# Decoder layer on one core: inverse norms of keys and queries ahead of path logits and values in VectorE's order

## The edit

Only the order of VectorE's instructions in the input stage changes. Blocks 2 and 3 of `unit_length` go ahead of the path logits, block 4 goes right behind them, block 5 takes the place behind the first values, and blocks 6 and 7 stay at the end.

```diff
                 if what == "pw":
-                    unit_length(0)
-                    unit_length(1)
+                    for i in range(4):
+                        unit_length(i)
 
                     filled(dve, ("pw", 0, 0))
...
                     dve.tensor_tensor(pwx[:, :, :], pwx[:, :, :], pws[:, :, 0:1].broadcast_to((P, TT, 3)),
                                       ALU.subtract).then_inc(logits, 1)
+                    unit_length(4)
                     continue
...
                     if n == 0:
-                        unit_length(2)
+                        unit_length(5)
...
-            for i in range(3, 2 * NBK):
+            for i in range(6, 2 * NBK):
                 unit_length(i)
```

## The computation

```python
def _l2norm(x, eps=1e-12):
    n = jnp.sqrt(jnp.sum(x * x, axis=-1, keepdims=True))
    return x / jnp.maximum(n, eps)

k = _l2norm(x @ Wk)
v = x @ Wv
q = _l2norm(x @ Wq)
r_fast = jax.nn.sigmoid(x @ Waf + baf)
r_slow = jax.nn.sigmoid(x @ Was + bas)
...
importance = jax.nn.sigmoid(jax.nn.gelu(x @ ir_w1 + ir_b1, approximate=False) @ ir_w2 + ir_b2)
path_w = jax.nn.softmax(x @ pw_w + pw_b, axis=-1)
neural_update = jax.nn.gelu(v @ nm_w1 + nm_b1, approximate=False) @ nm_w2 + nm_b2
...
_, outs = jax.lax.scan(step, init, xs)   # 64 steps over k, v, q, alphas, importance, path_w, neural_update
```

## Baseline

| | |
|---|---|
| time, median of 3 runs | 1292.11 us (1291.72 to 1292.63) |
| the profiled execution's own time | 1296.01 us |
| span of the profiled execution | 1294.3 us |
| PE, DVE, ACT, POOL busy | 84%, 61%, 44%, 48% |
| DVE busy in 62.00 to 71.50 us | 0.89 us |
| DVE busy in 71.50 to 83.00 us | 8.40 us |
| DVE busy in 83.00 to 120.00 us | 36.06 us of 37.00 |
| granted TensorE clock in 83 to 120 us, and in 120 to 140 us | 0.86, 0.59 |

### Its profile

One profiled execution on the slowest core, in us unless ns is written; L12 is line 12 of the kernel. 1 busy time (PEld: TensorE's weight loads), 2 busy tenths in 40 slices (PEclk: granted clock), 3 DMA queues, 4 the chain that ended last, 5 costly groups with the idle time before them and its releaser, 6 DMA issues. The chain is left out here.

```text
span 1294.3 us, 30617 instructions
## 1 busy us (share of the span) xinstructions
PE 1086.6 (84%) x11120; PEld 810.7 (63%) x11120; DVE 794.5 (61%) x1782; ACT 572.4 (44%) x1693; POOL 616.1 (48%) x819
## 2 busy tenths in 40 slices
PE   5993778879885559999999999999718999999993
PEld 3451556667662446666666666666607888888883
DVE  1367665555547647787787787777665454444445
ACT  1441111211110148888888888888612222222222
POOL 2232976677307037777778778777566000000000
PEclk8986675768556759999999999999959999999997
DMA  3000000000002060000000000000620000000001
GB/s 98 1 1 1 2 2 2 3 2 3 2 2 69 1 148 25 17 24 16 16 24 16 16 24 16 18 22 1 72 27 1 1 1 1 1 0 0 1 1 65
DMA packets 58062, 24.02 MB, mean 19 GB/s; under 512 B 39169, under 2 KB 57921, under 8 KB 57985
## 3 DMA queue, kind: packets, MB, share of 16 engines
q1 hardware_dynamic: 57984, 22.96, 8.0%
HBM read 16.66 MB, written 2.10 MB: 14 GB/s over the span
## 5 line engine op out<-in xcount | busy, mean ns | idle before, releaser
L1377 POOL TENSOR_TENSOR E<-E,RI 128x512 f32<-128x512 f32 x256 | 263.5, 1039 | 100.9 <-DVE RI L1442 100.5
L1296 PE MATMUL psU<-AT,Z 128*64 128x256 f32 x1024 | 138.6, 391 | 6.8 <-DVE x L1438 6.0
L1947 DVE TENSOR_TENSOR up_early<-up_early,e 128x512 f32<-128x512 f32 (+1 forms) x68 | 46.8, 688 | 155.6 <-PE e L1861 147.4
L1914 ACT ACTIVATE up_early<-e 128x512 f32<-128x512 f32 (+1 forms) x68 | 40.6, 598 | 214.6 <-PE e L1861 214.6
L1469 POOL MEMSET ln3eps<- 128x1 f32 x1 | 0.1, 98 | 276.8 <-POOLq L1837 276.8
L1307 DVE COPY AT<-psA 128x512 f32<-128x512 f32 x128 | 88.5, 692 | 60.4 <-PE psA L1283 58.3
L1877 PE MATMUL e<-down_parts,HH 128*128 128x256 f32 (+1 forms) x544 | 108.9, 283 | 0.7 <-DVE HL L1926 0.7
L1861 PE MATMUL e<-XTH,UH 128*128 128x512 f32 (+1 forms) x256 | 101.1, 395 | 1.7 <-PEq L1616 1.6
L1861 PE MATMUL e<-XTH,UL 128*128 128x512 f32 (+1 forms) x256 | 100.3, 392 | 0.0
L1861 PE MATMUL e<-XTL,UH 128*128 128x512 f32 (+1 forms) x256 | 99.7, 389 | 0.0
L1283 PEld LDWEIGHTS psA<-ident,E 64*128 64x128 f32 x2048 | 73.6, 139 | 33.0 <-issue 22.9
(11 more groups left out here) (336 smaller groups left out, 3292.1 us busy)
## 6 DMA issues: line engine op xcount, KB each, us to landing
x_tok<-in_x_dram SPq DMA_DIRECT2D x2, 2048.0 KB, 8.4
XX<-x SPq DMA_DIRECT2D x64, 64.0 KB, 2.0
CC<-in_ctx_dram SPq DMA_DIRECT2D x64, 64.0 KB, 2.2
up_late<-in_L_ffn_w_up_dram SPq DMA_DIRECT2D x6, 512.0 KB, 8.5
down<-in_L_ffn_w_down_dram SPq DMA_DIRECT2D x1, 2048.0 KB, 10.3
out_dram<-x SPq DMA_DIRECT2D x4, 512.0 KB, 4.2
up_early<-in_L_ffn_w_up_dram SPq DMA_DIRECT2D x2, 512.0 KB, 12.4
nm_w<-in_L_attn_nm_w_dram SPq DMA_DIRECT2D x2, 128.0 KB, 4.9
```

Of the source, the lines that this page charges most:

```text
L1296: mm = pe.matmul(rows(psU, d)[:, :], Z[:, qa % 2, jb, h * HD:(h + 1) * HD], AT[:, (a + d) % RA, jb, :], start=ha == 0 and jb == 0, stop=ha ...
L1377: pool.tensor_tensor(E[:, k % RE, :, :], E[:, k % RE, :, :], RI[:, k % RE, :].unsqueeze(2).broadcast_to((P, 2, NKEY)), ALU.mult).then_inc( ...
L1914: act.activation(SG[0:rows(c), c % 2, :], bk[2 * (c % 2)][P - rows(c):P, :], ACT.Silu).then_inc(sg_ok, 1)
L1947: dve.tensor_tensor(h, SG[0:rows(c), c % 2, :], bk[2 * (c % 2) + (c < NC)][0:rows(c), :], ALU.mult)\
```

## A guess before measuring

The prediction took VectorE to bound the input stage, with the recurrence starting when the last engine arrives. Filling its waits of 8.60 and 2.93 us would save 11.5 us, giving 1280.6 us, between 1277.8 and 1283.8 us.

## Timing with the edit

The kernel now needs 0.85% less time.

| | before | after |
|---|---|---|
| median time | 1292.63 us (1291.72 to 1295.15, 5 runs) | 1283.05 us (1280.68 to 1284.91, 5 runs) |
| ratio, 95% interval | | 0.9915 [0.9894, 0.9936] |
| the profiled execution: time, span | 1296.01, 1294.3 us | 1280.89, 1279.2 us |

The kernel is faster, by 9.6 us on the medians and by 11.0 us on the ratio (8.3 to 13.7 us by its interval). The two profiled executions differ by 15.1 us, more than any of these, so the trace has to be cut by stage before a share of it is put down to the change.

What follows compares the result with a forecast made beforehand.

Steps and rivals of the forecast that it cites:

- two blocks fill the first gap, one block the second, 11.5 us in all: VectorE's input stage: two scaling blocks use the 8.60 us logits' wait, block 4 the 2.93 us first-values wait; 11.5 us saved.
- The step on GpSimd: Input stage: VectorE's loss beside GpSimd remains within 2 us, moved onto blocks 6 and 7 and the first wide coefficient product.
- The steps on slack: Input stage: values copied by 84.9 not 83.3 us, within TensorE's slack; GpSimd starts 1.7 us later, off the path; ScalarE unchanged.
- The way to no gain that the prediction named: TensorE-bound work near the last third: half-clock stretch some 24 us longer would cost 12 us, giving 1292.5 us or more.

## Looking back

### Why the prediction was right, and where it missed

- The main cause: VectorE stood idle for 8.60 us waiting for the path logits' bank and for 2.93 us waiting for the first values, in an input stage that it ends. Scaling blocks (`unit_length`: clamp, reciprocal, product; 4.4 us each) from behind now fill both waits. From VectorE's first clamp to the end of its last coefficient product, the last instruction ahead of the recurrence, the stage took 66.81 us before and 54.54 and 54.55 us in two profiles after, 12.3 us less, and the kernel went from 1292.63 to 1283.05 us, and in a second series from 1293.02 to 1283.29 us (ratios 0.9915 [0.9894, 0.9936] and 0.9902 [0.9876, 0.9928]).
- That it is these gaps was shown by their parts. With two blocks moved ahead of the logits alone the stage took 56.75 us and the kernel 1286.33 us (ratio 0.9939); with one block moved behind the logits alone the stage took 63.07 us and the kernel 1290.63 us (0.9969). With two extra, unused blocks in the gap of the kernel before the stage took 66.71 us: 8.9 us of work that cost it nothing. With GpSimd's products left out, and the order as before, the stage took 61.92 us and the kernel 1289.73 us (0.9961): all the time that VectorE lost beside those products is 4.1 us, and the change won back only 0.5 of it.
- The step "two blocks fill the first gap, one block the second, 11.5 us in all" held: after the change no wait of VectorE is left between its first clamp and its last product. The stage gained 12.27 us, so the sum was 0.8 us low. About 0.5 us of that is a smaller loss beside GpSimd (next point), 0.2 us is assigned to nothing. The two waits are good to 1 us only: in the profile with GpSimd's products left out, in the same order, they were 7.82 and 2.93 us, 10.8 in all.
- The step on GpSimd was right in size and wrong in place. The loss was to remain within 2 us and to fall on blocks 6 and 7 and the first wide coefficient product. It went from 4.07 us (1.26, 1.75 and 2.57 us where 0.41, 0.69 and 0.41 are usual) to 3.53 us: block 7's clamp took 1.26 us, its product 1.75, and a small product of 48 columns, usually 0.21 us, took 1.83. Block 6's clamp kept its 0.41 us, and the wide instructions kept their 1.23 and 2.29 us, as GpSimd was done before they began.
- The steps on slack held. Counted from the first clamp, the last value copy ended 1.6 us later, GpSimd began 1.6 us later, and ScalarE's last instruction ended at the same time. The forecast was 1.6 us for the copies (84.9 against 83.3 us) and 1.7 for GpSimd, though its own working, a block that ends 1.8 us after the first values are there, gives 1.8 for both. ScalarE's end is 2.2 us ahead of VectorE's end now (14.5 before), so it did not catch the gain.
- The way to no gain that the prediction named, 24 us more of TensorE at half clock in TensorE-bound work, did not come: the two last stretches took 836.5 us before and 836.1 after, at the same granted clocks of 0.97 and 0.93.
- The time itself was put at 1280.6 us, between 1277.8 and 1283.8. The medians, 1283.05 and 1283.29 us, lie in the range, with 0.8 and 0.5 us to spare, but 2.5 and 2.7 us above its centre. The saving in the stage was forecast too low and not too high, so the distance lies outside it, in what the prediction put at nothing: the spread of what stands behind the stage, and of the median that it started from. The saving was taken off a median of three runs, 1292.11 us, while later medians of the same kernel were 1294.49 (15 runs) and 1293.02 us (17 runs); and executions of the changed kernel ran from 1275.41 to 1285.0 us. In the traces the recurrence, with the same instructions, took 274.9 us before, 271.2 and 272.9 after, 270.6 and 271.5 with the stage as long as before and extra work in its gap, and 274.0 with GpSimd's products left out, at mean granted clocks of 0.65 to 0.68. So nothing shows that the 3.7 us by which the recurrence was shorter in the first profile after are the change's, and neither a pair of profiles nor a median of five runs settles 2 us here. Each kernel's profile is of one execution; what made the others longer or shorter, and so why the medians moved by 9.6 and 9.7 us where the stage moved by 12.3, stays open.

### What to carry to other kernels

Look for idle time of the engine that ends a stage ahead of its long unbroken run, and for independent work that stands behind it: pieces of a size that fits the wait are worth the wait's full length, as long as every other engine's end stays earlier. Before the saving is summed, check the engine's in-order neighbours: here the copies that others wait for came 1.6 us later and had slack. Compare stages, from an event to an event of the same kind, and not spans, when another stage varies by 4 us with the same instructions.

### What the runs showed of the hardware that was not expected

- Some VectorE instructions wait for the end of the GpSimd instruction that runs beside them, and a short one can pay most. In the profile after the product of 48 columns took 1.83 us in place of 0.21 and ended at 98.91 us; GpSimd's last product ended at 98.85. In the profile before the clamp from 93.92 us ended at 96.49, 0.3 us after GpSimd's end at 96.20. With GpSimd's products left out the two clamps took 0.41 and 0.42 us, the wide product 0.69 and the small one 0.21. It goes the other way too: in the profile before, a square on GpSimd from 57.04 us took 1.49 us and not 1.04, beside a product of VectorE that had begun at 56.93. The reciprocals took 3.35 us each, beside GpSimd or not. The Trainium skill, "SBUF — State Buffer", section "SBUF: two separate sides", describes a port pair that VectorE and GpSimd share: whichever starts first holds it for the whole instruction and the other is blocked until then, where the VectorE instruction is in a two-port mode, or has two SBUF inputs while the GpSimd instruction reads SBUF. These rows agree with that for the two products, which have two SBUF inputs. The clamp has one tensor input, so by that section it would have to be in a two-port mode, which no row names; that it takes 0.41 us where the product of the same width takes 0.69 fits it.
- TensorE's clock fell to a half some 2 us into the logits' 64 matmuls of three columns, which it ran without idle time behind 512-column matmuls with short waits between them, and came back some 4 us into the 512-column matmuls of the values. These are TensorE's windows around it in the kernel before (stretch and length, busy time, granted clock, DMA share, GB/s):

```profile
59.80:61.80 2.00, 2.00 (x19) 0.94 0.00 0
61.80:69.80 8.00, 8.00 (x39) 0.50 0.00 0
69.80:71.80 2.00, 2.00 (x9) 0.50 0.00 0
71.80:73.80 2.00, 2.00 (x3) 0.50 0.00 0
73.80:75.80 2.00, 2.00 (x4) 0.65 0.00 0
75.80:78.00 2.20, 2.20 (x6) 1.00 0.00 0
```

  0.50 is the lower of its two levels, 1.2 GHz, and 1.00 the upper, 2.4 GHz. The place of the slow stretch varies: the logits' matmuls took 11.88 us in the profile before and 10.79 in the one after, where the clock fell 3 us into them, and the values' matmuls behind them 9.02 and 10.15. The logits' bank came 18.7 us after VectorE's first clamp here and 17.9 and 18.0 us after it in two other kernels with the same order up to there, so the gap that the blocks fill was 8.60, 7.82 and 7.93 us wide. The first values could be copied 22.3 us after the first clamp here, and 21.2 to 22.2 us after it in four other profiles where VectorE waited for them. A gap or a stage end read from one profile is good to some 1 us.
- Two series of the same kernel, the one with extra work in the gap, gave ratios whose intervals don't overlap, 1.0038 [1.0024, 1.0052] and 1.0006 [0.9994, 1.0017]. Why is open; a difference of 0.4% on this kernel needs a second series.
